# Two-layer gated attention and expert network: a fuller first attention tail, a layer norm in two parts, and earlier weight loads

## The chip, the core and the metric

The program runs on one core of a Trainium2 chip. The core has five engines with an instruction stream each: TensorE (PE, with its weight loads shown apart as PEld), VectorE (DVE), ScalarE (ACT), GpSimd (POOL) and SyncE (SP). They meet only through semaphores. Operands lie in on-chip memory (SBUF), matrix products land in eight PSUM banks, and transfers run in DMA queues; SP and POOL each issue into one of their own. The metric is the device time of one execution in microseconds.

## The reference, cut to what matters

```python
# x: 16 x 64 tokens of 256 (T = 1024); ctx: 16 x 64 x 256
x = x + tanh(g_xattn[0]) * attention0(layernorm(x), ctx)   # 16 heads, int8 fake-quantised projections
x = x + tanh(g_ffn[0])   * ffn0(layernorm(x))
x = x + tanh(g_xattn[1]) * attention1(layernorm(x), ctx, ctx)
x = x + tanh(g_ffn[1])   * ffn1(layernorm(x))

def ffn0(x):                                   # 8 experts of width 256, top 1
    logits = x @ router_w
    expert_idx = argmax(logits)
    xs = x * sigmoid(max(logits))[:, None]
    out = sum over e of (silu(xe @ gate_w[e]) * (xe @ up_w[e])) @ down_w[e]   # xe: xs where e was chosen, else 0
    return out + (silu(x @ shared_gate_w) * (x @ shared_up_w)) @ shared_down_w

def ffn1(x):                                   # 8 low-rank experts of rank 64 on one base of width 896, top 2
    bids = sigmoid(x @ conf_W.T + conf_b) * expert_wealth
    ...
    g = x @ base_gate + x @ gate_A[e] @ gate_B[e] * 0.25
    u = x @ base_up + x @ up_A[e] @ up_B[e] * 0.25
    h = silu(g) * u
    oe = h @ base_down + h @ down_A[e] @ down_B[e] * 0.25
    out = out + we[..., None] * oe
```

## The kernel before, in words

The 1024 tokens are 8 tiles of 128 rows (`NT = 8`); attention takes them as 4 pairs (`QUADS = 4`). `X` holds the running sum and `XN` the normalised rows. Each engine has a program of its own, written out in order; an engine does its instructions in that order and stops at a wait. Every product has a named place in a PSUM bank: a `banks.stage` lists the names in the order in which the banks are handed on. `stage.wait_full` waits until PE has filled one, `wait_emptied` and `claim` until it has been read. The stages, with their times in the profiled execution:

1. **First attention, to 109 us.** `attend0` runs once a pair. On DVE it quantises, normalises the contexts by their sums and adds the projection to `X` (L1778); DVE then goes straight on to the next pair's queries (L1711). After the last pair nothing of a following pair stands between its steps.
2. **Norm and routing, 109 to 127 us.** `layernorm` does all 8 tiles in one go: statistics (L1680), variance (L1688), then POOL raises it to the power of minus a half (L703), and DVE normalises 8 tiles. PE turns `XN` by pairs (`ffn_input`) and forms the router's logits, then turns the second layer's attention weights (`weights1`). DVE finds the expert of each token (`choose`, L1816), the score, scales all of `XN` by it (L1874), and computes for each token a slot in the list sorted by expert (L1856). POOL then scatters the scaled rows to a table in HBM, one DMA a tile (L713).
3. **24-tile loop, 127 to 223 us.** PE works through 24 tiles of rows with two tiles in flight: turn the rows, gate and up product (L1339), turn the hidden rows, down product (L1162). Tiles 0 to 7 are the shared expert on rows that SP has stored to the table, tiles 8 to 23 are the rows sorted by expert. SP loads a tile's rows (`expert_inputs`) into a ring of two and stores the results (`expert_outputs`). For a routed tile PE reads the expert's number into a register and takes its weights from there. Behind its 8 scatters, POOL issues the 3 loads of the second layer's base weights and 13 smaller ones (L734 to L740).
4. **Gather and norm, 223 to 243 us.** POOL gathers each token's routed result, DVE adds it and the shared one to `X` and normalises.
5. **Second attention, 243 to 316 us**, of the same pattern; while it runs, POOL and DVE split the second layer's weights into high and low parts. Its last pair is again followed by one `layernorm` of all tiles, the turns and the logits (`ffn_input(input1, 4)`).
6. **Base products, 330 to 372 us.** `dense(t)` for 8 tiles, three PE passes each (L1489 to L1491), needs the low part of its input (`dense_lo`, DVE), of which two may be ahead. Between `dense_lo(1)` and `dense_lo(2)` DVE does the second routing, from `bids` (L1977) to the chosen weights (L1988).
7. **23 low-rank tiles, 388 to 569 us.**

```python
            def ffn_input(stage, n):

                layernorm(n, xn_tile)
                for p in range(QUADS):
                    stage.wait_full(dve, f"logits{p}")
...
            with pe.Fori(0, NT // 2 - 1) as i:
                steps0(i, lambda n: E)
            pe.wait_ge(slots_ready, 1)
            with pe.Fori(0, ET0 // 4) as j:
                expert = experts_from(j * 4 + (NT - 2))
```

## Time and profile before

| | |
|---|---|
| three timed runs | 569.99, 576.48, 578.71 us; median 576.48 |
| the profiled execution: its own time, and the span of its instructions | 571.22 us; 569.2 us |
| mean granted clock of TensorE in it | 0.896 of full speed |
| busy, of the span | PE 451.3 us (79%), DVE 315.2 (55%), ACT 251.0 (44%), POOL 196.4 (35%) |

All times below are microseconds from the span's start in the profiled execution. A line number (L1339) is that of the kernel before. A busy time is a sum over an engine; which engine was waited for stands in the chain of waits, which is followed back from the last instruction. The windows view gives for a stretch each engine's busy time, the clock granted to TensorE as a part of full speed, and the share of time in which the DMA engines were busy.

### The profile page before, as it was taken

Reading aid. Unit: us, or ns where it says so; the run is one execution under the profiler, and the core shown is the slowest. Engines: PE = TensorE matmul, PEld = TensorE weight load, DVE = VectorE, ACT = ScalarE, POOL = GpSimd, SP = SyncE. Lnnn points to the kernel's source line nnn. Section 1 sums busy time; section 2 is a strip of 40 time slices with the busy share of each in tenths; the row PEclk is TensorE's granted clock in tenths of the full one; section 3 lists DMA queues with packets and bytes.
Section 4 is the critical chain, followed back from the end, with each engine's and each line's share of the span. In section 5 each row is a group of like instructions: output and inputs, shape, how many; then the busy total and the mean of one; then the engine's idle time right before and its main releaser. Section 6 shows DMA issues by size and latency. Waiting matters only on the chain.

```text
span 569.2 us, 9197 instructions
## 1 busy us (share of the span) xinstructions
PE 451.3 (79%) x2639; PEld 351.9 (62%) x2640; DVE 315.2 (55%) x711; ACT 251.0 (44%) x554; POOL 196.4 (35%) x193
## 2 busy tenths in 40 slices
PE   3679987478879885087886699967999999999980
PEld 2446755374445443065664588846888888888870
DVE  5876778735222223456564357515677777777650
ACT  2547866132222224023550236734666666666640
POOL 4100000014900001534000200056688888888741
PEclk9779999768998999578997679967999999999995
DMA  6990000043994221299800414463555555556513
GB/s 211 362 364 17 21 0 1 2 130 121 325 301 138 74 65 57 72 201 212 179 1 0 149 64 187 164 217 123 154 164 166 166 166 166 166 166 166 157 20 92
DMA packets 39529, 78.35 MB, mean 138 GB/s; under 512 B 4616, under 2 KB 31248, under 8 KB 39440
## 3 DMA queue, kind: packets, MB, share of 16 engines
q0 software_dynamic: 11840, 45.36, 28.8%
q1 hardware_dynamic: 27664, 32.67, 17.1%
q8 instruction: 14, 0.23, 0.2%
q14 instruction: 11, 0.09, 0.1%
HBM read 58.22 MB, written 20.84 MB: 139 GB/s over the span
## 4 chain that ended last, share of the span: by engine, by line
PE 63%; DVE 13%; ACT 8%; issue 7%; DMA 5%; SPq 2%; POOL 1%; POOLq 0%; DVEq 0%; ACTq 0%
PE bank L1162 15%; PE bank L1543 13%; PE bank L1155 12%; PE bank L1339 6%; ACT att L876 5%; PE bank L1534 4%; PE bank L1535 3%; DMA rings<-expert_inputs 3%; PE bank L1489 2%; PE bank L1491 2%; PE bank L1490 2%; DVE wB_parts L1931 2%; DVE att L1742 1%; DVE smax L1741 1%; PE bank L1230 1%
## 5 line engine op out<-in xcount | busy, mean ns | idle before, releaser
L703 POOL TENSOR_TENSOR rstd<-var_eps,minus_half 128x8 f32<-128x8 f32 x4 | 6.7, 1663 | 161.1 <-DVE var_eps L1688 161.1
L1339 PE MATMUL bank<-region,small_rings 128*128 (+1 forms) x96 | 52.5, 633 | 6.7 <-issue 5.6
L1155 PE MATMUL bank<-ident,rings 128*128 128x128 f32 x166 | 32.3, 301 | 31.2 <-issue 20.8
L794 POOL TENSOR_TENSOR early<-early 128x512 f32<-128x512 f32 (+1 forms) x46 | 52.1, 1157 | 8.0 <-ACT early L1071 7.3
L1543 PE MATMUL bank<-base_down_hi,hidT_hi 128*128 128x320 f32 x161 | 53.5, 332 | 1.2 <-DVE hidT_lo L2084 1.2
L2048 DVE TENSOR_TENSOR early<-bank,proj 128x512 f32<-128x512 f32 (+1 forms) x92 | 52.8, 615 | 2.3 <-PE bank L1535 1.8
L1155 PEld LDWEIGHTS bank<-ident,early 128*128 128x128 f32 x241 | 30.4, 153 | 32.6 <-issue 23.4
L1543 PE MATMUL bank<-base_down_hi,hidT_lo 128*128 128x320 f32 x161 | 49.8, 309 | 0.0
L1543 PE MATMUL bank<-base_down_lo,hidT_hi 128*128 128x320 f32 x161 | 49.7, 309 | 0.0
L1155 PE MATMUL bank<-ident,early 128*128 128x128 f32 x241 | 39.2, 296 | 12.0 <-POOL tile_expert L663 9.2
L786 POOL DMA_INDIRECT sum_rows<-yrow,add_ids x23 | 37.1, 1613 | 26.5 <-DVE yrow L2072 23.1
L1155 PEld LDWEIGHTS bank<-ident,rings 128*128 128x128 f32 x166 | 21.1, 153 | 36.0 <-issue 26.5
L775 POOL DMA_INDIRECT rings<-token_rows,gather_ids x23 | 23.2, 1009 | 55.2 <-DVE wB_parts L1931 48.7
L1534 PE MATMUL bank<-wB_parts,xaT_hi 128*128 x92 | 38.4, 418 | 1.4 <-DVE xaT_lo L2053 1.4
L844 ACT ACTIVATE proj<-bank 128x512 f32<-128x512 f32 (+3 forms) x48 | 24.7, 533 | 33.6 <-PE bank L1155 22.1
L844 ACT ACTIVATE hidT_hi<-bank 128x512 fp32r<-128x512 f32 (+1 forms) x46 | 24.8, 542 | 27.7 <-PE bank L1155 27.6
L951 ACT ACTIVATE early<-bank 128x256 f32<-128x256 f32 x24 | 9.2, 384 | 58.7 <-PE bank L1339 58.7
L1535 PE MATMUL bank<-wB_parts,xaT_lo 128*128 x92 | 34.9, 379 | 0.0
L2084 DVE TENSOR_TENSOR hidT_lo<-bank,hidT_hi 128x512 fp32r<-128x512 f32 (+1 forms) x46 | 28.4, 619 | 9.6 <-ACT hidT_hi L844 9.6
L1885 DVE COPY rings<-bank 128x256 f32<-128x256 f32 x24 | 10.2, 425 | 39.4 <-PE bank L1155 39.4
L1162 PE MATMUL bank<-turned,proj 128*128 128x256 f32 x96 | 28.3, 455 | 4.3 <-ACT turned L844 4.2
L1543 PEld LDWEIGHTS bank<-base_down_hi,hidT_hi 128*128 128x128 f32 x161 | 30.3, 188 | 1.7 <-issue 1.7
(277 smaller groups left out, 1096.0 us busy)
## 6 DMA issues: line engine op xcount, KB each, us to landing
base_rows<-proj SPq DMA_DIRECT2D x8, 896.0 KB, 3.5
region<-in_L_ffn_gate_B POOLq DMA_DIRECT2D x2, 1792.0 KB, 17.0
region<-in_L_ffn_up_B POOLq DMA_DIRECT2D x2, 1792.0 KB, 33.5
rings<-expert_inputs SPq DMA_DIRECT2D x24, 128.0 KB, 2.1
expert_outputs<-yrow SPq DMA_DIRECT2D x24, 128.0 KB, 1.7
expert_inputs<-yrow SPq DMA_DIRECT2D x2, 1024.0 KB, 9.4
region<-in_L_ffn_gate_w SPq DMA_DIRECT2D x2, 1024.0 KB, 9.0
region<-in_L_ffn_up_w SPq DMA_DIRECT2D x2, 1024.0 KB, 9.9
```

Of the source, the lines that this page charges most:

```text
L786: pool.indirect_dma_start(sum_rows, bass.IndirectOffsetOnAxis(ap=add_ids[:, t:t + 1], axis=0), yrow[:, t % 2, :], None, compute_op=ALU.add ...
L794: pool.tensor_tensor(hid[:, t % 2, lo:hi], act_g[:, t % 2, lo:hi], hid[:, t % 2, lo:hi], ALU.mult).then_inc(hid1_ready, 1)
L844: return act.activation(dst, src, ACT.Copy)
L876: ins = act.activation(kT_heads[:, m, :, h, :], psum[5][:, bass.ts(m, 2 * P)].rearrange("p (b s) -> p b s", b=4), ACT.Identity, bias=bk_he ...
L1155: ins = pe.transpose(out[0:blk.shape[1], at:at + rows], blk, idt[0:rows, 0:rows])
L1162: ins = pe.matmul(out, lhsT, rhs, start=(n == 0), stop=(n == len(pairs) - 1))
L1339: ins = pe.matmul(psum[bank][:, 0:2 * F0], xT[:, s, k, :], wgu0[:, bass.ds(e * (KD * 2 * F0) + k * 2 * F0, 2 * F0)], start=(k == 0), stop= ...
L1534: pe.matmul(out, xaT_hi[:, g % 2, a, :], wB1_r[:, cols], start=True, stop=False)
L1535: stage.filled(pe.matmul(out, xaT_lo[:, g % 2, a, :], wB1_r[:, cols], start=False, stop=True), f"{name}{half}_{g}")
L1543: ins = pe.matmul(psum[6][:, at:at + R + D], h[:, f, :], w[:, f, at:at + R + D], start=(f == 0 and w is down_hi and h is hidT_hi), stop=(f ...
L2048: stage.empty(tt(dst[:, g % 2, lo:hi], psum[2 * half + a][:, 0:hi - lo], gu_rows[:, g % 2, a, lo:hi], ALU.add), f"{name}{half}_{g}")
L2084: stage.empty(tt(hidT_lo[:, lo:hi, :], psum[4 + half][:, 0:(hi - lo) * P].rearrange("p (f t) -> p f t", f=hi - lo), hidT_hi[:, lo:hi, :].b ...
```

## The change: what moves

In stage 2 and 3: the statistics of each pair are taken as soon as the pair is added to `X`, and variance, power and normalisation run for 6 tiles first (`FIRST`) and for the last 2 later. A new stage `tail0` puts on PE, around the last pair's steps: the turns of the second layer's attention weights (ahead of the contexts), the turns and logits of the first three pairs, and the shared expert's 8 tiles, taken directly from the turned input. DVE adds their results straight to `X`; they no longer pass through HBM. The row loop is left with the 16 routed tiles; its PE code is unrolled, a tile's expert is read into a register once, one down product ahead. The scaling by the score goes from DVE to 8 operations on ACT. On POOL the 3 base loads wait for the last context product (`o1`) and stand ahead of the last pair's power, the 13 others behind that and ahead of the scatters. SP's first row load waits for all 8 scatters.

In stage 5 and 6: statistics and variance of the first 6 tiles stand ahead of the last pair's `pT` copy, their normalisation in the wait for the last projection; the base products start when the first three pairs are turned and their logits done; the last pair's turn and logits stand inside `dense(0)` and `dense(1)`, and the second routing behind them.

```diff
-    TILES0 = NT + ET0
+    TILES0 = ET0
...
+            def shared_gate_up(t, between=None):
+                name = f"gu_{t}"
+                tail0.wait_emptied(pe, f"xnT{t // 2}")
+                tail0.claim(pe, name)
+                for k in range(KD):
+                    ins = pe.matmul(psum[tail0.bank(name)][:, 0:2 * F0], inputT0[t // 2][:, k, bass.ts(t % 2, P)],
+                                    w0[:, bass.ds(SHARED + k * 2 * F0, 2 * F0)], start=(k == 0), stop=(k == KD - 1))
+                    if k == 0 and between:
+                        between()
+                tail0.filled(ins, name)
...
+            def shared_step(t):
+                shared_gate_up(t + 1, lambda: shared_hidden_T(t))
+                shared_down(t)
...
+            probs_T(tail0, 0, QUADS - 1, 0)
+            pe.wait_ge(loaded["l1_weights"], 16 * 4)
+            weight1_T(0)
+            weight1_T(1)
+            probs_T(tail0, 0, QUADS - 1, 1)
+            weight1_T(2)
+            weight1_T(3)
+            contexts(tail0, 0, QUADS - 1)
+            turn_input(tail0, 0, 0)
+            turn_input(tail0, 0, 1)
...
+            tail0.filled(logits0(2), "logits012")
+            shared_step(0)
+            shared_step(1)
+            turn_input(tail0, 0, 3)
+            shared_gate_up(3, lambda: shared_hidden_T(2))
+            tail0.claim(pe, "logits3")
+            tail0.filled(logits0(3), "logits3")
+            shared_down(2)
+            shared_step(3)
+            shared_step(4)
+            positions(tail0, 6, NT, 1)
+            shared_step(5)
+            shared_step(6)
+            shared_hidden_T(7)
+            shared_down(7)
...
-            with pe.Fori(0, NT // 2 - 1) as i:
-                steps0(i, lambda n: E)
-            pe.wait_ge(slots_ready, 1)
-            with pe.Fori(0, ET0 // 4) as j:
...
+                    gate_up0(ffn0, f"gu{1 - s}", i, 5 - 4 * s, 1 - s, weights0(t + 1), between)
+                    weights0(t + 2 if t + 2 < TILES0 else t + 1)
+                    down0(ffn0, f"hT{s}", f"y{s}", i, 4 * s + 3, s, weights0(t))
...
+            shared_silu(4)
+            shared_hidden_T(3)
             act.wait_ge(max_ready, 1)
             act.activation(score[:, :], best[:, 0, :], ACT.Exp, scale=-1.0).then_inc(score_exp_ready, 1)
+            shared_silu(5)
+            shared_hidden_T(4)
+            act.wait_ge(score_ready, 1)
+            scale_rows(range(0, 4))
+            shared_silu(6)
+            shared_hidden_T(5)
+            scale_rows(range(4, NT))
...
-            dve.wait_ge(xn_stored, 16 * QUADS)
-            step.then(tt(xn3, xn3, score[:, :].rearrange("p (t a) -> p t a", a=1).broadcast_to([P, NT, D]), ALU.mult))
-            slots(route0, 6, NT, slot0[:, :], T)
...
+            shared_result(3)
+            shared_hidden(5)
+            slots(tail0, 6, NT, slot0[:, :], 0)
+            shared_result(4)
+            shared_hidden(6)
...
+                    if t == 0 and half == 1:
+                        turn_input(dense1, NT, QUADS - 1)
+                    if t == 1 and half == 0:
+                        dense1.claim(pe, "logits3")
+                        dense1.filled(logits1(QUADS - 1), "logits3")
...
+                if not front:
+                    attn1.wait_emptied(dve, "y", QUADS - 2)
+                    row_stats(range(FIRST))
+                    variances(range(FIRST))
                 stage.wait_full(dve, "pT", i)
                 stage.empty(dve.tensor_copy(p1T[:, :, :], psum[6][:, 0:2 * P].rearrange("p (a t) -> p a t", a=2)), "pT")
...
-            tt(bids[:, :, :], lg, over_e(confb_bc[:, :], NT), ALU.add).then_inc(z_ready, 1)
             dense_lo(0)
             dense_lo(1)
+            dve.wait_ge(rstd_ready, 6)
+            normalise_pair(QUADS - 1)
...
+            tt(bids[:, :, :], lg, over_e(confb_bc[:, :], NT), ALU.add).then_inc(z_ready, 1)
```

PE at the last pair's contexts (`bank1<-att`), before. Behind them stand the turn of the quantised contexts (`oint_ready`), the projection, and then the turns of the normalised rows (`xn_ready`):

```order
L1257 MATMUL bank1<-att 64x34 [waits bank1_emptied,bank3_emptied,bank2_emptied]
L1257 MATMUL bank1<-att 64x34 x15
L1155 MATMUL bank5<-ident_bf,rings0 128x128 [waits bank5_emptied,oint_ready]
L1155 MATMUL bank5<-ident_bf,rings0 128x128 x3
L1162 MATMUL bank7<-proj,rings0 128x256 [waits bank7_emptied,bank5_emptied]
L1162 MATMUL bank7<-proj,rings0 128x256 x3
L1155 MATMUL bank4<-ident,x_and_xn 128x128 [waits bank4_emptied,xn_ready]
L1155 MATMUL bank4<-ident,x_and_xn 128x128 x3
```

The same place on PE now; L1378 is the shared expert's gate and up product, L1212 with `router` the logits:

```order
L1301 MATMUL bank1<-att 64x34 x15
L1205 MATMUL bank4<-ident,x_and_xn 128x128 [waits bank4_emptied,xn_ready]
L1205 MATMUL bank4<-ident,x_and_xn 128x128 x3
L1205 MATMUL bank0<-ident,x_and_xn 128x128 [waits bank0_emptied,xn_ready]
L1205 MATMUL bank0<-ident,x_and_xn 128x128 x3
L1205 MATMUL bank6<-ident,conf_raw 128x8 [waits bank6_emptied]
L1205 MATMUL bank6<-ident,conf_raw 128x8
L1212 MATMUL bank7<-router,turned 128x8 [waits bank4_emptied,bank7_emptied]
L1212 MATMUL bank7<-router,turned 128x8 x3
L1378 MATMUL bank1<-region,turned 128x512 [waits bank1_emptied,bank4_emptied,ffn0_loaded]
L1378 MATMUL bank1<-region,turned 128x512
```

The turn of the quantised contexts now stands behind two pairs' turns, their logits and the first shared product.

POOL from the second layer norm's power on, before:

```order
L703 TENSOR_TENSOR rstd<-var_eps,minus_half 128x8
L713 DMA expert_inputs<-x_and_xn,slot0 3072x256 x8
L727 DMA att<-in_L1_ffn_base_gate 128x2x896
L728 DMA att<-in_L1_ffn_base_up 128x2x896
L729 DMA base_down<-in_L1_ffn_base_down 128x7x256
L734 DMA att<-in_L1_ffn_gate_A 128x8x64
L735 DMA att<-in_L1_ffn_up_A 128x8x64
L734 DMA att<-in_L1_ffn_gate_A 128x8x64
L735 DMA att<-in_L1_ffn_up_A 128x8x64
L738 DMA att<-in_L1_ffn_down_A 128x8x64 x7
L740 DMA att<-in_L1_ffn_down_B 64x8x256 x2
L745 DMA rings<-expert_outputs 128x8x256
```

The same on POOL now:

```order
L706 TENSOR_TENSOR rstd<-var_eps,minus_half 128x6
L715 DMA att<-in_L1_ffn_base_gate 128x2x896
L716 DMA att<-in_L1_ffn_base_up 128x2x896
L717 DMA base_down<-in_L1_ffn_base_down 128x7x256
L706 TENSOR_TENSOR rstd<-var_eps,minus_half 128x2
L723 DMA att<-in_L1_ffn_gate_A 128x8x64
L724 DMA att<-in_L1_ffn_up_A 128x8x64
L723 DMA att<-in_L1_ffn_gate_A 128x8x64
L724 DMA att<-in_L1_ffn_up_A 128x8x64
L727 DMA att<-in_L1_ffn_down_A 128x8x64 x7
L729 DMA att<-in_L1_ffn_down_B 64x8x256 x2
L734 DMA expert_inputs<-x_and_xn,slot0 2048x256 x8
```

The 8 scatters now stand behind all 16 weight loads and the last pair's power, and the load of the shared results is gone.

DVE at the end of the second attention, before, from the last pair's `pT` copy (`proj<-bank6`) on:

```order
L1941 COPY proj<-bank6 128x256 [waits bank6_full]
L1942 RECIPROCAL rsum1<-psums 128x2
L1948 TENSOR_SCALAR rings<-bank7,rsum1 128x256 [waits bank7_full,dve_step]
L1949 TENSOR_SCALAR rings<-bank7,rsum1 128x256 [waits dve_step]
L1680 BN_STATS stats<-x_and_xn 128x6 [waits bank5_emptied]
L1680 BN_STATS stats<-x_and_xn 128x6 x5
```

The same copy on DVE now:

```order
L1802 BN_STATS stats<-x_and_xn 128x6 [waits bank5_emptied]
L1802 BN_STATS stats<-x_and_xn 128x6 x5
L1807 BN_AGGR meanvar<-stats 128x2 [waits dve_step]
L1807 BN_AGGR meanvar<-stats 128x2 x5
L1810 TENSOR_SCALAR var_eps<-meanvar 128x6 [waits dve_step]
L2120 COPY proj<-bank6 128x256 [waits bank6_full]
```

The six statistics and their variance moved from behind the copy to ahead of it.

## Rows read from the trace of the kernel before

**Rows 1.** Chain of waits: start, length, what; pieces on which the prediction rests.

```profile
61.27 0.76 DVE x_and_xn L1778
...
145.61 6.96 DMA rings<-expert_inputs
...
160.93 9.00 DMA rings<-expert_inputs
...
222.81 20.23 issue
...
342.18 0.23 PE bank L1489
```

**Rows 2.** Windows: stretch, length, busy of PE, PEld, DVE, ACT, POOL, clock, DMA share, GB/s.

```profile
109.00:116.00 7.00, 0.86 (x4) 0.29 (x2) 4.54 (x18) 0.00 (x0) 1.64 (x1) 0.50 0.00 0
116.00:131.00 15.00, 13.31 (x77) 11.65 (x78) 7.96 (x26) 7.11 (x14) 0.00 (x0) 0.77 0.48 149
...
170.00:222.00 52.00, 46.91 (x166) 25.54 (x166) 12.22 (x29) 14.32 (x41) 0.90 (x1) 0.97 0.26 81
318.00:330.00 12.00, 10.19 (x48) 10.10 (x48) 3.94 (x15) 3.25 (x7) 1.66 (x3) 0.50 0.53 176
```

**Rows 3.** Timeline, first attention's end and routing: start, length, engine, line, operation.

```profile
99.50 1.09 PE L1155 MATMUL bank<-ident,att 128*128 128x128 f32 x8 [1.00 <-ACT att L897]
...
114.11 1.64 POOL L703 TENSOR_TENSOR rstd<-var_eps,minus_half 128x8 f32<-128x8 f32 x1 [97.60 <-DVE var_eps L1688]
...
124.02 0.22 DVE L1816 TENSOR_REDUCE best<-logits 128x8 f32<-128x64 f32 x1
...
127.97 1.28 ACT L951 ACT_TABLE_LOAD   x1
```

**Rows 4.** Line 713, the scatters: duration min/median/max in ns, first and last start.

```profile
L713 POOL DMA_INDIRECT expert_inputs<-x_and_xn,slot x8: 960/963/1216, 133.5 to 142.7; - x8
```

**Rows 5.** Timeline, POOL: first and last of the 13 smaller weight loads' issues.

```profile
146.12 0.95 POOL L734 DMA_DIRECT2D att<-in_L_ffn_gate_A  x1
...
155.78 1.47 POOL L740 DMA_DIRECT2D att<-in_L_ffn_down_B  x2
```

**Rows 6.** Timeline, PE in the 24-tile loop.

```profile
145.26 1.02 PE L1339 MATMUL bank<-region,small_rings 128*128 128x512 f32 x2
...
147.12 1.12 PE L1339 MATMUL bank<-region,small_rings 128*128 128x512 f32 x2
...
183.25 1.03 PE L1162 MATMUL bank<-region,rings 128*128 x4
...
186.50 1.03 PE L1162 MATMUL bank<-region,rings 128*128 x4
...
188.40 1.12 PE L1339 MATMUL bank<-region,small_rings 128*128 x2 [0.88 <-issue]
```

**Rows 7.** The view of DMA issues: queue, count, KB each, median us to landing.

```profile
rings<-expert_inputs SPq DMA_DIRECT2D x24, 128.0 KB, 2.1
...
expert_inputs<-x_and_xn,slot POOLq DMA_INDIRECT x8, 2.5
```

**Rows 8.** Timeline, the second attention's end and the first base products.

```profile
305.56 0.42 DVE L1941 COPY proj<-bank 128x256 f32<-128x256 f32 x1 [1.39 <-PE bank L1155]
...
308.16 2.05 DVE L1680 BATCH_NORM_STATS2 stats<-x_and_xn 128x6 f32<-128x256 f32 x6
...
313.92 0.75 DVE L1959 SCALAR_TENSOR_TENSOR x_and_xn<-bank,gates,x_and_xn 128x512 f32<-128x512 f32 x1 [3.71 <-PE bank L1162]
...
321.52 1.71 PE L1162 MATMUL bank<-confT,turned 128*128 128x8 f32 x8
...
329.44 0.23 DVE L1977 TENSOR_TENSOR bids<-logits,confb_bc 128x64 f32<-128x64 f32 x1
330.10 0.77 PE L1489 MATMUL bank<-base_hi,xT_hi 128*128 128x512 f32 x1 [1.01 <-issue]
...
335.07 0.16 DVE L1988 TENSOR_TENSOR weight<-best 128x8 f32<-128x8 f32 x1
```

More of the change, by code:

```diff
@@ L912, in attend0 @@
                         key_heads(stage, m, i)
[L913 to L914 removed]
+                copy_ointT(stage, i)
             copy_ctxT(attn0_head, 0)
@@ new lines, in shared_hidden_T, with scale_rows @@
+            def shared_hidden_T(t):
+                tail0.wait_full(act, f"hT_{t}")
+                src = psum[tail0.bank(f"hT_{t}")][:, 0:KD * P].rearrange("p (f t) -> p f t", f=KD)
+                tail0.empty(copy(hidT0[:, t % 2, :, :], src), f"hT_{t}")
+            def scale_rows(tiles):
+                for t in tiles:
+                    act.activation(XN[:, bass.ts(t, D)], XN[:, bass.ts(t, D)], ACT.Copy, scale=score[:, t:t + 1]
+                                   ).then_inc(scaled_ready, 1)
@@ L1269, in attend0 @@
                 for s in range(2):
-                    ins = product(psum[7][:, bass.ts(s, D)], [(ointT[:, s, k, :], wp0T[:, k, :]) for k in range(KD)])
+                    ins = product(psum[stage.bank("y")][:, bass.ts(s, D)], [(ointT[:, s, k, :], wp0T[:, k, :]) for k in range(KD)])
                 stage.filled(ins, "y")
+            def attend0(stage, i, pair):
+                tokens_T(stage, i, pair + 1)
+                context_T(stage, i, pair + 1)
+                probs_T(stage, i, pair, 0)
+                queries(stage, i)
+                keys(stage, i)
+                probs_T(stage, i, pair, 1)
+                queries_T(stage, i, pair + 1)
+                contexts(stage, i, pair)
+                values(stage, i)
+                scores(stage, i, pair + 1)
+                contexts_T(stage, i, pair)
+                projection(stage, i, pair)
             context_T(attn0_head, 0, 0)
@@ new lines, in _ @@
+            weight1_T(2)
[3 more added lines that the diff above has]
+            turn_input(tail0, 0, 1)
+            transposes(tail0, "confT", 0, psum[6], [conf_raw[:, bass.ts(k, P)] for k in range(KD)], ident)
+            tail0.claim(pe, "logits012")
+            logits0(0)
+            pe.wait_ge(loaded["ffn0"], 16 * 6 * KD)
+            shared_gate_up(0)
+            logits0(1)
+            contexts_T(tail0, 0, QUADS - 1)
+            turn_input(tail0, 0, 2)
@@ L1368, in experts_from @@
                 return expert
-            def steps0(i, expert):
+            for i in range(TILES0 // 2 - 1):
                 for s in range(2):
+                    t = i * 2 + s
                     if s == 0:
@@ L1778, in attend0 @@
                 step.then(stt(x_pair, y_tok[:, :, :].rearrange("p a d -> p (a d)"), gates[:, 0, 0:1], x_pair, ALU.mult, ALU.add))
+                row_stats((2 * pair, 2 * pair + 1))
+            def attend0(stage, i, pair):
+                queries(stage, i, pair + 1)
+                for s in range(2):
+                    context_rows(stage, i, s)
+                quantised_contexts(stage, i)
+                values(stage, i)
+                if pair + 2 < QUADS:
+                    tokens(pair + 2)
+                shift_scores(stage, i)
+                scaled_projection(stage, i, pair)
+                residual(stage, i, pair)
             tokens(0)
```

410 lines of the change are left out of this document (236 added, 174 removed), and 7 rows, old and new, of the table tail0.

## The prediction, made before the change was timed

> **What bounds the kernel now.** I read the chain of waits first, then the windows of the stretches that it names, then single rows there. TensorE is on the chain for most of the span, but not in every stage. In the first attention DVE is: the addition to `X` ends at 62.03 and the next pair's queries begin there without a gap [rows 1]. After the last pair PE does 0.86 us of work in 7 us at a granted clock of 0.50, and in the next 15 us, though busy for 13.3, it has a clock of 0.77 [rows 2]: this tail is a string of small steps from engine to engine. In the 24-tile loop PE bounds a tile at 3.25 us (the down products at 183.25 and 186.50) [rows 6], but two waits of 6.96 and 9.00 us for loaded rows stand in the chain [rows 1], just when POOL has issued the weights for the second layer (146.12 to 157.25) [rows 5]. The 20.23 us from 222.81 to the second attention are gather and norm [rows 1]. The second attention ends in the same string: norm of all tiles, turns, logits, at a clock of 0.50 [rows 2], until the base products begin at 330.10 [rows 8].
>
> **The change part by part.** I work on the profiled execution, 571.22 us, and follow the new times from the left.
>
> A. *Statistics in the first attention.* Two statistics of 2.05 / 6 = 0.34 us each [rows 8] now stand between addition and queries, on DVE's chain, with gaps 0.75 a pair. For pairs 0 and 1 nothing hides them: +1.5.
>
> B. *The last pair's contexts.* Of the second layer's 16 weight turns half fall into PE's wait for probabilities; the other half, priced by eight turns in 1.09 us, stand ahead of the contexts, which began at 100.6 [rows 3]. Now 100.6 + 1.5 + 1.1 = 103.2, and they end 3.3 later, at 106.5. In what was idle PE (109 to 116) now stand two pairs' turns, their logits and the first shared product. The last pair's own steps are no fewer; their norm waits for 2 tiles instead of 8 and the other six tiles' logits are done. I put the first `shared_step` at 114.1.
>
> C. *Shared steps.* A row-loop tile takes 3.25 [rows 6]. A shared step lacks its two row turns (about 0.4), but PE waits between the end of the gate product at 146.28 and the next one at 147.12, 0.84 [rows 6], since silu, its multiplication and a copy follow one another on ACT and DVE; with that wait in each step a step is 3.25 - 0.4 + 0.84 = 3.7. Two steps, the last pair's turn (0.5), gate and hidden of tile 3 (2.2) and its logits (0.9) put the choice of experts at 114.1 + 7.4 + 3.6 + 0.4 = 125.5, against 124.02 before [rows 3]. The positions stand behind step 4: 114.1 + 7.4 + 5.1 + 7.4 = about 133.9, the slots some 2.1 later, 136.0. The last shared tile ends on PE at about 143.
>
> D. *POOL, and the routed rows.* The power began at 114.11 before and took 1.64 [rows 3]; with 2.6 from A and B and, on DVE ahead of it, a pair's normalisation and two of the shared tiles' multiplications, I put the last pair's at 118.5. Behind it POOL issues 13 loads, which took 146.12 to 157.25, 11.1 [rows 5]. It is free at 131.3, 4.7 before the slots, so the issues are hidden by shared tiles; were that cover gone, each microsecond beyond counts fully. The first scatter started 1.2 behind the slots and the eighth (142.7 - 133.5) = 9.2 later [rows 4]; landing takes 2.5 and a row load 2.1 [rows 7]. First routed rows: 136.0 + 1.2 + 9.2 + 2.5 + 2.1 = 151.0. The eight scalings on ACT lie beside the scatters, and the 2 us of scaling that left DVE no longer stand ahead of the slots; that is in the 2.1. PE is idle for about 8 us there.
>
> E. *Sixteen tiles.* 16 x 3.25 = 52.0. To it come 3.2 for filling and draining the two tiles in flight, and a start at a low clock: from 116 to 131 a clock of 0.77 gave away up to 3.5 [rows 2]; between 0 and 3.5 I take 2. A register load ahead of a gate product cost 0.88 [rows 6]; the new loads stand ahead of a down product, and I count one at the head, 1. Together 58.2, and the loop ends at 209.3 instead of 222.8: **13.5 less**. The waits of 6.96 and 9.00 are not in it: the last weight landed at 169.93, where the second wait ended [rows 1], 12.7 behind the last issue at 157.25 [rows 5]; from 131.3 that is 144, ahead of 151. Gather and norm behind the loop stay at 20.2. The final multiply-add of the shared result that goes from there lay beside the gathers: nothing.
>
> *A rule against it.* The new tail mixes functions on ACT: exponentials of the last probabilities, silu, the score's exponential, silu again. A table load took 1.28 us at 127.97 [rows 3]; three now stand in the tail where there was one, and at 1.28 the fifth silu is ready just when its gate product is, so they cost nothing. The Trainium skill ("ScalarE: Activation LUTs", section "Table sets: the hidden batching unit") says to batch calls by table set and gives about 2.7 us a switch. By that figure, an estimate, the slots would come about 2.8 us later and the sum would be 557 instead of 554; the trace's 1.28 is less than half of it.
>
> F. *End of the second attention.* Six statistics (2.05 [rows 8]) and their variance now precede the `pT` copy, which waits for PE at 305.56 [rows 8]; DVE has had 1.39 of idle there, so the copy slips by about 1.5, and the last projection's addition from 313.92 to 315.4. PE then turns three pairs (12 turns of 0.14 [rows 3], twice that at half clock, 3.3) and does their logits (1.71 a pair [rows 8], 5.1): 315.4 + 3.3 + 5.1 = 323.8 instead of 330.10. But `dense_lo(2)` still stands behind the second routing on DVE, and that needs the last pair's logits, now inside `dense(1)`. Tiles 0 and 1 took 330.10 to 342.18 [rows 1, 8], 12.1; of that I give the first, at the lower clock, 7.2. So `bids` come at 323.8 + 7.2 + 1.4 for turn and logits = 332.4, against 329.44 [rows 8]. From `bids` to the weight took 329.44 to 335.23 [rows 8], 5.8, and the low part stands 0.2 behind it; so `dense(2)` begins at about 338.4, against 342.18: **3.8 less**, of the 6.3 that the early start gains. Bounds: 1.8, if the wait for it lets the clock fall, and 6.3, if the routing is not waited for.
>
> **Sum:** 571.2 - 13.5 - 3.8 = 553.9, say 554, or 0.970 of the profiled execution. That one is low among the four times known (569.99, 571.22, 576.48, 578.71; mean 574.1); 0.970 of the mean is **557**.
>
> **The rivals.**
>
> *The clock falls in the tail.* The shared steps are no denser than a row-loop tile, with a wait of 0.84 in each, and before them stand waits for the last pair. Before, 116 to 131 was 13.3 us busy and still had 0.77 [rows 2]; 318 to 330 was 10.2 of 12 busy at 0.50 [rows 2]. If five steps ahead of the slots run at half clock, each costs up to 2 more: +4 to +10, 558 to 564 by the profile, 561 to 567 here. For it: both windows; against it: the loop's tiles ran at 0.97 from 170 to 222 [rows 2] with the same products and similar waits.
>
> *More is saved than I count.* If `dense(2)` is not held by the routing (-2.5) and the idle stretch ahead of the routed rows is shorter because shared tiles take only their 2.9 of work (5 x 0.8 = -4), 547 to 550 by the profile, 551 here.
>
> *The weights meet the routed rows: slower.* POOL issues its 13 loads only behind the last pair's power. If the tail runs late, or the base loads are still in flight, the last weight lands not at 144 but behind 151, the point from which it decides: 7 us. Then scatters queue behind loads (about +5) and the two waits of 6.96 and 9.00 return, less the 2.1 of a load that each would have anyway, 11.8, now with no shared tile beside them, each with a restart at low clock (2 x 2): 554 + 20.8 = 575 by the profile, 578 here. Against it: there is nothing else in the queues from 110 to 116 (DMA share 0.00 [rows 2]). The Trainium skill ("DMA: Bandwidth & Descriptors", section "Queues, rings and completion order") says that on each DMA engine descriptors of one ring are taken in order, by which the scatters, in POOL's queue, can't overtake the weights; the two waits of [rows 1], which are SP's loads, show only that rows are late while weights move.
>
> *The unrolled tiles don't keep their pace.* The trace has no straight-line run of such tiles. Break-even is 17.3 / 16 = 1.1 more a tile, 4.3 instead of 3.25; nothing speaks for that much, and 0.3 a tile would give 562.
>
> **How the numbers follow.** My forecast, 553 to 560 here, 0.45. Clock or unrolled tiles, 560 to 568: 0.27. More saved, 546 to 552: 0.17. Weights meet rows, or several small losses that add up, 570 and more: 0.11. The range that holds 8 in 10 leaves out the slower rival and the far end of the gain: 546 to 569. What a measurement of this kernel can tell from no change is about 2%, so faster means under 565: 0.45 + 0.17 + four fifths of 0.27 = 0.83, which I lower to 0.80 for what I have not thought of; within 2%, 565 to 588, 0.15; slower 0.05.
>
> **What would show it.** First scatter at about 137 and first routed product at 151, with PE idle for some 8 us before; no wait for routed rows over 1 us after that; loop end at 209; `dense(2)` 3 to 5 us nearer to the second attention's end. A. shows as 0.75 of statistics in each pair's DVE chain. Wrong would be: a granted clock of 0.5 from 107 to 145; POOL still issuing weights when the slots are written; a chain of waits with `expert_inputs` again; routed tiles of over 3.5 us.

## The result, and the profile after

The changed kernel takes 552.7 us (median of 4, 551.21 to 554.1); the kernel before, on the same chip, 573.72 (median of 4, 569.99 to 578.71). The ratio is 0.9643, with a 95% interval of 0.9595 to 0.9691. The profiled execution took 553.84 us with a span of 551.6, against 571.22 and 569.2 before: 17.4 us less, where the medians differ by 21.0. The stages below are read from these two executions. Of the 17.6 us of span, 11.15 are gone when the second attention begins (231.89 instead of 243.04), and 6.3 more when the third base tile does: up to the last addition the second attention takes 1.8 longer, and behind it 8.1 less. From there on both kernels take the same, 226.9 and 227.0.

The chain of waits of the changed kernel (start, length, what); its line numbers are those of the changed kernel, in which L1459 is the routed gate and up product, L1205 a turn:

```profile
104.09 0.76 DVE stats L1802 x2
...
114.94 1.28 ACT L938
...
146.45 6.40 issue
152.85 0.67 PE bank L1205 x2
153.52 0.02 issue
153.54 0.39 ACT small_rings L846
153.94 0.99 issue
154.93 3.58 PE bank L1459 x4
...
211.34 20.55 issue
...
324.73 0.50 PE bank L1611
```

Both waits for `expert_inputs` of [rows 1] are gone. In their place stands one wait of 6.40 us for the first routed rows, which begins after the last shared tile. The loop ends at 211.34 instead of 222.81; the 20.55 behind it answer to the 20.23 of before. The third base tile begins at 324.73, 113.4 after the loop's end; before it was 342.18 - 222.81 = 119.4.

The windows (columns as in [rows 2]) of the tail, the wait and the routed stretch:

```profile
107.00:115.00 8.00, 7.34 (x66) 5.50 (x64) 6.16 (x17) 2.41 (x6) 2.72 (x3) 1.00 0.64 234
115.00:123.00 8.00, 6.36 (x25) 3.25 (x24) 5.86 (x16) 2.92 (x6) 3.11 (x4) 1.00 0.45 162
...
147.00:152.00 5.00, 0.00 (x0) 0.00 (x0) 0.00 (x0) 0.00 (x0) 1.94 (x2) 0.59 0.26 89
152.00:208.00 56.00, 52.12 (x182) 28.33 (x182) 12.56 (x30) 16.03 (x46) 0.00 (x0) 0.95 0.23 70
```

Where PE had 0.86 us of work in 7 at a clock of 0.50 [rows 2], it now has 7.34 in 8 at full clock. The timeline of the same stretch, by engine (PE contexts, ACT table load, DVE choice and slots, POOL last load and scatters):

```profile
104.78 3.30 PE L1301 MATMUL bank<-att 128*64 128x34 f32 x64
...
131.09 1.28 ACT L977 ACT_TABLE_LOAD   x1
...
127.67 0.22 DVE L1983 TENSOR_REDUCE best<-logits 128x8 f32<-128x64 f32 x1
...
138.06 0.17 DVE L2023 TENSOR_SCALAR slot<-slot_f 128x8 int32<-128x8 f32 x1
...
130.27 1.38 POOL L729 DMA_DIRECT2D att<-in_L_ffn_down_B  x2
139.22 1.09 POOL L734 DMA_INDIRECT expert_inputs<-x_and_xn,slot  x1 [7.57 <-DVE slot L2023]
...
148.30 0.97 POOL L734 DMA_INDIRECT expert_inputs<-x_and_xn,slot  x1 [0.30 <-issue]
```

The choice of experts comes 3.65 later than before (124.02 [rows 3]), and the first scatter 5.7 later (133.5 [rows 4]), but all 8 shared tiles lie ahead of the routed rows now, and POOL had been idle for 7.57 when the slots came. The end of the second attention, on DVE and PE:

```profile
296.21 0.41 DVE L2120 COPY proj<-bank 128x256 f32<-128x256 f32 x1
...
304.57 0.75 DVE L2139 SCALAR_TENSOR_TENSOR x_and_xn<-bank,gates,x_and_xn 128x512 f32<-128x512 f32 x1 [3.74 <-PE bank L1212]
...
306.37 0.96 PE L1212 MATMUL bank<-confT,turned 128*128 128x8 f32 x8
...
309.55 0.77 PE L1611 MATMUL bank<-base_hi,xT_hi 128*128 128x512 f32 x1
...
318.81 0.23 DVE L2166 TENSOR_TENSOR bids<-logits,confb_bc 128x64 f32<-128x64 f32 x1
```

From the addition to the first base product it is 5.0 us now; before it was 330.10 - 313.92 = 16.2 [rows 8]. The logits of the first pair, 1.71 before [rows 8], take 0.96.

### The profile page after: what moved, and what is told of

It is laid out like the page before. It is cut to its first block, busy times and chain, and to the rows that moved or that the text cites. A ratio compares the mean times of both kernels' runs of the same rounds, so it can differ in the third digit from the quotient of the medians.

```text
span 551.6 us, 8880 instructions
## 1 busy us (share of the span) xinstructions
PE 445.1 (81%) x2623; PEld 346.7 (63%) x2624; DVE 311.2 (56%) x707; ACT 252.7 (46%) x556; POOL 198.2 (36%) x194
## 4 chain that ended last, share of the span: by engine, by line
PE 65%; DVE 14%; issue 8%; ACT 8%; POOL 2%; DMA 1%; POOLq 0%; DVEq 0%; ACTq 0%
PE bank L1212 17%; PE bank L1665 13%; PE bank L1205 10%; PE bank L1459 6%; ACT att L878 4%; PE bank L1656 4%; PE bank L1657 3%; PE bank L1378 2%; PE bank L1611 2%; PE bank L1613 2%; PE bank L1612 2%; PE bank L1280 2%; DVE wB_parts L2106 2%; DVE att L1871 1%; DVE smax L1870 1%
## 5 line engine op out<-in xcount | busy, mean ns | idle before, releaser
L706 POOL TENSOR_TENSOR rstd<-var_eps,minus_half 128x8 f32<-128x8 f32 (+2 forms) x6 | 7.4, 1240 | 162.9 <-DVE var_eps L1810 162.9
L1205 PE MATMUL bank<-ident,rings 128*128 128x128 f32 x150 | 29.1, 303 | 35.3 <-issue 27.5
L1205 PEld LDWEIGHTS bank<-ident,early 128*128 128x128 f32 x241 | 29.0, 146 | 30.3 <-issue 20.1
L1205 PE MATMUL bank<-ident,early 128*128 128x128 f32 x241 | 37.6, 286 | 10.7 <-POOL tile_expert L666 9.1
L1205 PEld LDWEIGHTS bank<-ident,rings 128*128 128x128 f32 x150 | 19.3, 155 | 40.4 <-issue 33.9
L1459 PE MATMUL bank<-region,small_rings 128*128 x64 | 35.6, 644 | 2.7 <-ACT small_rings L846 2.7
L1212 PE MATMUL bank<-turned,proj 128*128 128x256 f32 x96 | 28.9, 463 | 3.9 <-ACT turned L846 3.8
L738 POOL DMA_INDIRECT x_and_xn<-expert_outputs,slot x8 | 7.7, 961 | 67.4 <-DMA expert_outputs<-yrow 65.2
L878 ACT ACTIVATE att<-bank,bk_heads,headmask 128x256 f32<-128x256 f32 x64 | 29.6, 612 | 3.9 <-PE bank L1212 3.9
```

The costliest lines, as they stand in the source:

```text
L878: ins = act.activation(kT_heads[:, m, :, h, :], psum[5][:, bass.ts(m, 2 * P)].rearrange("p (b s) -> p b s", b=4), ACT.Identity, bias=bk_he ...
L1205: ins = pe.transpose(out[0:blk.shape[1], at:at + rows], blk, idt[0:rows, 0:rows])
L1212: ins = pe.matmul(out, lhsT, rhs, start=(n == 0), stop=(n == len(pairs) - 1))
L1459: ins = pe.matmul(psum[bank][:, 0:2 * F0], xT[:, s, k, :], w0[:, bass.ds(at + k * 2 * F0, 2 * F0)], start=(k == 0), stop=(k == KD - 1))
```

## The experiments

Times are medians of 4 with the ratio to the kernel before, run on the same chip in the same job; that kernel's median lay between 570.95 and 575.46 in the jobs, so differences of under some 4 us between totals of different jobs say little, and the stages of the traces decide. "The changed kernel" is 552.7 us.

The traces differ in one stretch that lies ahead of every step changed below. From the second addition to `X` in the first attention to the third it is 21.9 us in the changed kernel (81.37 to 103.30) and in the kernels e1, e2, e3, e7 and e9, but 20.0 in the other seven, with the same instructions on PE and DVE. The windows view shows it from 87 to 92, first for the changed kernel, then for e6, whose code is the same up to its additional products at 144:

```profile
87.00:92.00 5.00, 5.00 (x39) 4.56 (x38) 2.50 (x8) 5.00 (x12) 0.00 (x0) 0.50 0.02 3
```

```profile
87.00:92.00 5.00, 4.95 (x42) 4.14 (x40) 3.91 (x12) 5.00 (x13) 0.00 (x0) 1.00 0.02 5
```

Where the clock fell to 0.50, the third pair's contexts took 4.77 us and the products behind them 5.42; where it stayed at 1.00, it was 3.30 and 3.72. When the clock falls there differs from trace to trace; what decides it was not tried. So 2 us of a loop's end can come from a place that no edit touched. Where two kernels differ in it, I count from the third addition: in the changed kernel (103.30 to 211.34) the loop ends 108.0 behind it.

**The weights loaded late again (e1_late_weights).**

```diff
-            tail0.wait_full(pool, "o1")
-            pool.dma_start(base_gu[:, :, 0, :], l1f["base_gate"].rearrange("(k p) f -> p k f", p=P)).then_inc(loaded["base1"], 16)
...
             for n in range(NT):
                 scatter(slot0, n)

+            pool.dma_start(base_gu[:, :, 0, :], l1f["base_gate"].rearrange("(k p) f -> p k f", p=P)).then_inc(loaded["base1"], 16)
...
```

> One part undone: all 16 weight loads of the second layer stand behind the 8 scatters on POOL again, as before the change; all else is the changed kernel. My account: the scatters start no earlier (POOL was free at 131.7, the slots came at 138.2), the loads are issued from about 149 to 163, and the rows of the first routed tiles queue behind them as in the kernel before (6.96 and 9.00 us), now with no shared tile beside: 10 to 16 us slower than the changed kernel. Rival: the DMA engines are busy only 0.23 of the time in the routed stretch, so the loads find room there: 0 to 2 us slower.

556.77 us (554.55 to 558.83), ratio 0.971 (0.9637 to 0.9783). The chain of waits of this kernel:

```profile
146.82 11.84 issue
158.66 0.68 PE bank L1204 x2
...
164.98 8.25 DMA rings<-expert_inputs
...
220.26 20.47 issue
```

The first rows come 5.8 later, and the next ones are waited for for 8.25, much as in [rows 1]; the loop ends at 220.26, 8.9 later than in the changed kernel, below the 10 to 16 that I gave. The first wait fell partly into what was idle already, and there was only one further wait, not two. The rival is wrong: in the window from 152 to 160 the DMA engines were busy all the time:

```profile
152.00:160.00 8.00, 0.66 (x2) 0.29 (x2) 0.00 (x0) 0.38 (x1) 8.00 (x10) 0.50 1.00 392
```

Of the 8.9 us only 5.0 are left in the span. The stretch behind, the same instructions in the same order, went faster than in the changed kernel: 46.5 instead of 49.6 us from the last pair's addition to the wait for the low-rank tiles' rows (312.78 to 359.23, against 304.57 to 354.17). In the ten us from that addition on the granted clock was 1.00 here, and 0.84 and then 0.50 in the two halves of the same stretch in the changed kernel. When the clock comes back there differs from kernel to kernel; what decides it was not tried.

**The second attention's end as before (e2_second_end_before).**

```diff
-            for p in range(QUADS - 1):
-                turn_input(dense1, NT, p)
-            dense1.claim(pe, "logits012")
...
+            turn_input(input1, NT, 0)
+            turn_input(input1, NT, 1)
+            for p in range(QUADS):
+                if p + 2 < QUADS:
+                    turn_input(input1, NT, p + 2)
...
-                    row_stats(range(FIRST))
-                    variances(range(FIRST))
...
+            layernorm(5, xn_tile)
```

> One part undone: the end of the second attention and the start of the base products as before the change (norm of all tiles in one go, four turns and logits, routing, then the base products); all else is the changed kernel. My account, from the two traces (6.3 us less from the second attention's start to the third base tile): 5 to 7.5 us slower than the changed kernel. Rival: the early start gains nothing because the second routing holds the third base tile anyway, and the stretch only shifted with what stood before it: 0 to 2 us slower.

558.33 us (557.08 to 560.57), ratio 0.9755 (0.9685 to 0.9826): 5.6 slower. From the third pair's addition to the rows of the low-rank tiles it takes 70.1 us (289.00 to 359.10), as before the change (301.10 to 371.36, 70.3); the changed kernel takes 63.7 (290.51 to 354.17). So this part is worth 6.4 in the changed kernel. With the first part in place and this one taken back the stretch takes what it took before the change, so the gain is not the first part's. Its size moves with the clock: with the changed kernel's code there, the stretch takes 61.0 in the late-weights kernel (298.22 to 359.23) and 63.0 to 63.2 in e3, e4, e5, e6 and e9, by which the part would be worth up to 9.1.

**A routed tile's register read directly ahead of its product (e3_no_prefetch).**

```diff
                     gate_up0(ffn0, f"gu{1 - s}", i, 5 - 4 * s, 1 - s, weights0(t + 1), between)
-                    weights0(t + 2 if t + 2 < TILES0 else t + 1)
                     down0(ffn0, f"hT{s}", f"y{s}", i, 4 * s + 3, s, weights0(t))
```

> One line undone: a routed tile's expert is read into its register directly ahead of the gate product that needs it, no longer one down product ahead. The loop stays unrolled, each register is still read once. My account: the read stands in PE's way, 0.5 to 0.9 us in each of 16 tiles, as at 188.40 in the kernel before: 6 to 13 us slower. Rival: the pace of 3.25 us comes from the unrolled code, not from the early read: 0 to 1.5 us slower.

559.72 us (557.35 to 563.7), ratio 0.9773 (0.9687 to 0.9858). The chain of waits shows one tile's cycle:

```profile
167.32 0.61 issue
167.94 1.12 PE bank L1459 x2
169.06 0.44 PE bank L1205 x4
169.49 0.86 PE bank L1459 x2
170.35 0.86 PE bank L1212 x4
171.22 0.62 issue
```

Each cycle is 3.90 instead of 3.25, with a gap of 0.61 ahead of the gate product, and the loop ends at 220.55, 9.2 later. The loop was unrolled as in the changed kernel, so the pace of 3.25 us comes from the early read.

**The copy ahead of silu (e4_copy_first).**

```diff
             shared_silu(0)
-            shared_silu(1)
             shared_hidden_T(0)
-            shared_silu(2)
+            shared_silu(1)
             shared_hidden_T(1)
```

(and so for all 8 tiles.)

> ACT's order in the shared steps changed: the copy of a tile's turned hidden rows stands ahead of the next tile's silu, not behind it. My account: the down product no longer waits 0.7 us behind silu and copy in each step, a step falls from 3.8 to about 3.1 us, five of them stand ahead of the slots, and all that follows moves with the slots: 2.5 to 4 us faster than the changed kernel. Rival: the steps get shorter, but the first scatter is held by POOL's issues of the weights (free at 131.7) or by the scaled rows: 0 to 1 us faster.

548.23 us (547.64 to 548.71), ratio 0.957 (0.9506 to 0.9634): 4.5 faster. The chain shows a step without a wait (gate and up L1378, hidden turn L1205, down L1212):

```profile
119.08 0.86 PE bank L1378 x2
119.94 0.22 PE bank L1205 x2
120.16 0.86 PE bank L1378 x2
121.02 0.86 PE bank L1212 x4
```

That is 2.8 us a step, against 3.82 in the changed kernel. The loop ends at 207.82, 3.5 earlier, but 1.6 of that stand already at the third addition (101.75). Counted from there it ends after 106.1, 2.0 earlier, less than I gave. Two things took from the gain: the clock, 1.00 in the changed kernel's tail, was 0.82 from 115 to 123 here, and the third table load (130.34 to 131.62) now stood in the chain of waits. POOL's issues held nothing: it was still idle for 5.30 us ahead of the first scatter (135.43).

**One table load instead of three (e5_one_table).**

```diff
             for s in range(2):
                 exps(tail0, 0, s)
+            act.activation(weight[:, 0, :], minus_half[:, :], ACT.Silu)
...
-            act.activation(score[:, :], best[:, 0, :], ACT.Exp, scale=-1.0).then_inc(score_exp_ready, 1)
+            act.activation(score[:, :], best[:, 0, :], ACT.Silu).then_inc(score_exp_ready, 1)
...
-            step.then(ts(score[:, :], score[:, :], 1.0, None, ALU.add))
-            dve.reciprocal(score[:, :], score[:, :]).then_inc(score_ready, 1)
+            step.then(dve.reciprocal(best[:, 0, :], best[:, 0, :]))
+            tt(score[:, :], score[:, :], best[:, 0, :], ALU.mult).then_inc(score_ready, 1)
```

> The changed kernel with one table load in the first tail in place of three, off the chain: one silu of a constant directly behind the last exponentials brings the table in while ACT has nothing to do, and the score is formed as silu(m) / m instead of 1 / (1 + exp(-m)). My account: of the three loads of 1.28 us only the first stands in the chain (114.94), ahead of the first shared tile's silu; the other two end 0.34 us before they are needed: 1 to 1.6 us faster than the changed kernel. Rival 1: all three count: 3 to 4 us faster. Rival 2: none does, since the last pair's own steps hold the tail: no change.

550.95 us (550.11 to 551.72), ratio 0.9613 (0.9551 to 0.9675). The loop ends at 209.35, 2.0 earlier, but the third addition comes 2.3 earlier already (101.04). Counted from it the loop ends after 108.3, against 108.0: nothing is gained. The load was not off the chain of waits (L953 is the silu of a constant, L1302 the last pair's contexts):

```profile
100.60 1.28 ACT L953
...
103.33 3.27 PE bank L1302 x64
```

It stands ahead of ACT's copies for these contexts, which now begin 2.29 behind the third addition instead of 1.48. From their start to the slots it is 32.5 instead of 33.5 (103.33 to 135.87, against 104.78 to 138.23). So the load at 114.94 had cost about 0.9 there, and its new place took 0.8 back. In effect it is what my second rival said, no change, for a reason that neither account had.

**PE kept busy in the wait for the rows, 14 products and 7 (e6_busy_wait, e9_busy_wait_7).**

```diff
             shared_hidden_T(7)
             shared_down(7)
+            keep_busy(14, w0[:, bass.ds(SHARED, 2 * F0)])
```

> The changed kernel with 14 more products (128x512, results unused) on PE in its wait of 6.4 us for the first routed rows, about 6.0 us of work. My account: the clock no longer falls there, the gate products of the first two routed tiles take half of their 3.58 us, and the second tile starts earlier: 2 to 3.5 us faster. Rival: the start of the routed tiles is held by row loads, copies and register reads, not by the clock: 0 to 1 us.

> As e6_busy_wait, with 7 instead of 14 additional products: a 128x512 product took 0.87 us there, not 0.43, so that 14 of them ran 3.4 us past the arrival of the rows; 7 end before it. My account: from the first routed rows' turn to the loop's end 56.7 us as in e6_busy_wait, not 58.5, and no overrun: 1.5 to 2 us faster than the changed kernel at the loop's end. Rival: the clock falls again in the rest of the wait: no change.

With 14: 554.04 us (552.77 to 558.34), ratio 0.9686 (0.9611 to 0.9761). I had taken a 128x512 product for 0.43 us; it takes 0.86 (12.02 for the 14), and PE began with the rows only at 156.40. The gate products then took 1.99 instead of 3.58, and from that turn to the loop's end it was 56.5 us instead of 58.5: the low clock cost 2.0. With 7: 551.47 us (549.51 to 552.38), ratio 0.9599 (0.9534 to 0.9664); loop end at 212.00, 58.4 behind the rows' turn, no gain there. The chain of the kernel with 7:

```profile
147.10 6.01 PE bank L1402 x14
153.11 0.52 issue
153.63 0.42 PE bank L1205 x2
...
154.47 1.03 issue
155.50 3.68 PE bank L1464 x4
```

and its windows:

```profile
153.00:155.00 2.00, 0.52 (x3) 0.20 (x2) 0.00 (x0) 0.38 (x1) 0.00 (x0) 1.00 0.21 70
155.00:157.00 2.00, 1.50 (x2) 0.84 (x3) 0.00 (x0) 0.00 (x0) 0.00 (x0) 0.63 0.20 66
```

The clock stayed at 1.00 through the wait, up to 155, and fell in the gate product itself, after PE had done 0.42 us of work between 153.11 and 155.50. In that gap a register read stands (the 1.03). The gap's length alone does not decide it: in the resized kernel below PE did the same 0.42 us of work between 144.97 and 148.19, and the gate products took 1.99.

**PE kept busy in the waits of the last pair (e7_busy_end).**

```diff
+                else:
+                    keep_busy1(6, 1)
                 pe.wait_ge(p1_ready, pair + 1)
```

(6, 6, 4 and 2 products in four waits.)

> The changed kernel with 18 more products (128x256, results unused) on PE in the four waits of the second attention's last pair. My account: what the end of the second attention gains hangs on TensorE's clock, which fell at 297 and came back at 315: the projection takes 1.9 instead of 3.78 us and the first base tile's first half 2.6 instead of 5.1 us, less what the second routing on DVE holds at the third base tile: 2 to 5 us faster. Rival: the chain there is DVE's (statistics, power, routing), PE's speed does not matter: 0 to 1 us faster.

550.43 us (548.51 to 551.83), ratio 0.9598 (0.9532 to 0.9664). From the third pair's addition to the low-rank rows 62.1 us (289.22 to 351.31) instead of 63.7: 1.6, below what I gave. The projection fell from 3.80 to 1.83 as expected, but the products overran their waits (2.79 for six), so that the last addition came no earlier behind the third (14.1 in both). What is left stands behind that addition, 18.6 us to the third base tile instead of 20.2. But in e3, e4, e5, e6 and e9, without these products, it is 18.7 to 18.8 there, and the whole stretch 63.0 to 63.2: most of the 1.6 is the clock's difference between the traces, and a gain of the products is not shown.

**All together, and resized (e8_all, e10_all_resized, e11_all_early_slots).**

> All of it together: the copy ahead of silu (-4.5 us measured by itself), the table off the chain, the additional products in the wait for routed rows, in the last pair of the second attention, and also in the wait for the gathers (72 products, about 17 of 20.5 us) and for the first low-rank tile's rows. My account: the parts stand at different places and add: 8 to 15 us faster than the changed kernel, 538 to 545 us. Rival: the parts compete (the scatters are then held by POOL's issues, the base products by DVE): 5 to 7 us faster.

> As e8_all, with the additional products resized to end ahead of what PE waits for: 8 in the wait for routed rows, 38 in that for the gathers, 16 ahead of the low-rank tiles; 18 in the last pair of the second attention as before. My account: loop end 3.5 (copy first) + 2.0 (table) + 1.8 (clock) earlier, second attention 1 to 2 and its end 3 less: 539 to 543 us. Rival: the parts compete: 545 to 548 us, no better than the copy ahead of silu alone.

> As e10_all_resized, with the positions on PE and the slots on DVE one shared tile earlier (and 4 instead of 8 additional products in the wait, which gets shorter). My account of the cover: POOL's 13 issues then end no longer ahead of the slots, so that the first scatter moves by less than the shared step of 3.1 us: it begins where POOL gets free, 1 to 2.5 us earlier than in e10_all_resized, and the total falls by as much. Rival: the scatters are not held by POOL: 3 us faster; or the rows then meet the last weights in the queues: slower than e10_all_resized.

The first: 555.75 us (555.1 to 556.77), ratio 0.97 (0.9639 to 0.9762), 3 us slower than the changed kernel, at the highest mean clock of all, 0.968. Both accounts missed: the 72 products held PE for 31.08 us where the wait was 20.5. Resized: 547.23 us (544.15 to 548.86), ratio 0.9529 (0.9455 to 0.9602); loop end at 203.01, 8.3 earlier, of which 2.3 stand at the third addition (101.00). The other 6.0 are more than the 2.0 of the copy first and the 2.0 of the clock in the wait. The one table load and the tail's clock (1.00 from 115 to 123, where the copy-first kernel had 0.82) can both have given the rest; they were not separated. The wait for the gathers still ended with 5.66 us of idle and a low clock behind it (0.72 from 225 to 232). The total fell short of what I gave and lies where the rival had it.

With the positions a shared tile earlier:

```diff
             shared_step(3)
-            shared_step(4)
             positions(tail0, 6, NT, 1)
+            shared_step(4)
```

543.8 us (543.43 to 544.81), ratio 0.948 (0.942 to 0.954). POOL in this kernel:

```profile
127.86 1.38 POOL L729 DMA_DIRECT2D att<-in_L_ffn_down_B  x2
130.87 1.09 POOL L734 DMA_INDIRECT expert_inputs<-x_and_xn,slot  x1 [1.63 <-ACT x_and_xn L948]
```

The first scatter is 1.7 earlier than in the resized one (132.61). It was held neither by the slots nor by POOL's issues (idle 1.63 ahead of it) but by the first scaled row on ACT, which I had in neither account. No rows met the weights. The rows' turn begins 1.7 earlier too (144.62 and 146.35), but the loop ends no earlier (203.52 and 203.01): with 4 products in the wait the clock fell, and the first gate products took 3.78, against 1.99 in the resized kernel. The 3.4 us by which the total fell lie behind the loop, in the same instructions; they are not the early slots' doing.

**The first register reads ahead of the wait (e12_reads_ahead).** Against the kernel before it, the two reads go ahead of the wait, and 6 products instead of 4 stand behind them.

```diff
             pe.wait_ge(slots_ready, 1)
+            weights0(0)
+            weights0(1)
+            keep_busy(6, w0[:, bass.ds(SHARED, 2 * F0)])
             rows_T(ffn0_head, "xT0", 0, 0, 0, 16)
```

> As e11_all_early_slots, with the first two routed tiles' register reads taken out from between the rows' turn and the gate product, to ahead of the wait for the rows, and 6 additional products behind them. My account of the start of the routed tiles: two reads of 1.0 and 0.8 us stand in the chain there, and in e9_busy_wait_7 the gap of 2.4 us around the first of them was enough for the clock to fall during the gate product (3.68 us for what takes 2); with the reads gone that gap is under 1.3 us: from the first rows' turn to the loop's end 3 to 3.8 us less, total 539.5 to 541.5 us. Rival: the clock falls in any case, only the reads' 1.8 us go: 541.5 to 542.5 us.

539.76 us (538.52 to 544.88), ratio 0.9434 (0.9371 to 0.9498), the fastest. The chain of waits:

```profile
144.80 0.45 PE bank L1206 x2
145.25 0.02 issue
145.27 0.39 ACT small_rings L846
145.66 0.13 issue
145.79 1.99 PE bank L1464 x4
```

From the rows' turn to the loop's end it is 55.2 us (144.80 to 199.96), against 58.9 in the kernel before it (144.62 to 203.52): 3.7 less. Against the resized kernel, in which the clock had not fallen (146.35 to 203.01, 56.7), it is 1.5 less, the reads alone; the other 2.2 are the clock's, with the first gate products at 1.99 instead of 3.78. Both fit my account, and the rival, by which the clock falls in any case, is wrong. Whether the reads' place or the 2 more products kept the clock is not shown. That it needs the gap closed is not shown either, since it held in the resized kernel without.

## Why the prediction was right, and where it missed

The profiled execution took 553.84 us, the sum was 553.9. The median of 552.7 lies in the range of 546 to 569 and just below the 553 to 560 to which I gave the most; the gain by medians is 21.0, where I had given 17. The stages moved by the mechanisms that I named. That the sum came out so closely is luck: two terms of 2 to 2.5 us missed in opposite directions.

A held: from the first addition to the second it is 19.97 instead of 19.32, 0.65 a pair for 0.75.

B and C held where TensorE's clock did. In e6, with the same code, the last pair's contexts began at 102.71 (103.2 in the prediction), the choice came at 125.61 (125.5) and the slots at 136.17 (136.0). In the changed kernel's trace the three come at 104.78, 127.67 and 138.23, each 2.1 later. All of that stands in the third pair, where the clock fell to 0.50; the sum had no term for this. A step took 3.82, not 3.7. The wait that I had put into a step is there, and the copy-first kernel shows that it is ACT's order that makes it: it gives back 1.0 a step.

The statement that table loads cost nothing failed for the first of the three: 114.94 to 116.22 is on the chain, and without it the slots come 0.9 nearer to the contexts in the one-table kernel. The Trainium skill ("ScalarE: Activation LUTs", section "Table sets: the hidden batching unit") asks to batch by table set; the one-table kernel, which does, shows no gain at the loop's end, since its one load stood on the chain as well. The same page's section "What ACT_TABLE_LOAD costs" in the Trainium skill gives about 1283 ns for the load and about 1380 ns of drain beside it. The trace agrees with the first, 1.28 us, and shows no drain: ACT's copy ended at 114.92 and silu began at 116.23, so that a switch cost 1.31, and the measurement decides.

D held: POOL was free at 131.65 (131.3; the third pair's 2 us are in it, so by itself it came earlier than I thought), eighth scatter 9.1 behind the first (9.2), rows at 152.85 (151.0, late by the 2 of the third pair), PE idle 6.4 (8). What it is worth that the weights land ahead of the rows is shown by the late-weights kernel (8.9 at the loop's end); that the early issue is covered, by POOL's 7.57 of idle.

E's stretch of 58.2 was 58.5, with 3.25 a tile without a gap and 2.0 for the low clock, as priced. I had counted one register read at the head, 1; two stand there, 1.0 and 0.8, and by difference filling and draining took 2.7 for 3.2. The loop's gain was 11.5 for 13.5, by the 2 us of the third pair.

F is the term that was mis-sized: 3.8, measured 6.3. The copy's delay was right (the second attention up to the last addition takes 1.8 more, for 1.5). But I had priced turns and logits at half clock, 8.4 us; they took 5.0 after the addition, since their inputs are normalised in the wait, PE follows the projection without a pause, and the logits run partly at full clock (0.96 for the first pair's and 2.52 for the next two pairs', where one took 1.71). The routing does hold the third base tile, with a wait of 1.26, as I said. The size hangs on the clock: in the late-weights kernel, where it held, the third base tile begins 31.6 behind the third pair's addition (298.22 to 329.79), in the changed kernel 34.2. The sum, 17.3, came out at 17.6 of span because the 2 us lost in the first attention and the 2.5 gained here nearly cancel.

Of the rivals, the falling clock was wrong for the changed kernel's tail (1.00 from 107 to 147), though not for the copy-first kernel's (0.82 from 115 to 123), and right for the wait behind it, where 2 us had been counted. More was saved than I counted, but not by that rival's reason: the routing did hold the third base tile, and steps without a wait came only with the copy ahead of silu, worth 2.0 at the loop's end and not 4. Weights that meet the rows did not occur; the late-weights kernel made them meet, 8.9 at the loop's end where I had put 20.8, and it was still 14 us faster than the kernel before. Unrolled tiles kept their pace.

## What to carry to other kernels

Work that needs nothing from a chain of small steps (here a shared expert on rows already at hand) belongs into that chain's waits, and what goes out to memory and back only to be summed can stay. Transfers that are needed later must be issued so early that they have landed when the next small, urgent ones start. In filled waits the order on the helping engines decides: a copy that releases the next product goes ahead of the function that nobody waits for yet. And before a stage's earlier end is put down to an edit, compare the traces at a point ahead of the edit: here the same instructions reached it 2 us apart, as much as the edits were worth.

## What the runs showed of the hardware that I had not expected

A register read cost 0.61 to 0.62 us in front of a gate product when PE had to wait for it, and 1.0 and 0.8 at the loop's head. A 128x512 product of f32 took 0.86 us at full clock. The mean clock does not tell the time: 0.968 with 555.75 us, 0.913 with 552.7. And the same instructions behind the loop took 46.5 or 49.6 us as the clock came back earlier or later, so a change worth 9 us at its place showed as 4 to 5 in the total. In the first attention the same stretch took 20.0 or 21.9 us, with a clock of 1.00 or 0.50 in it.
